# Moving 23 residual ("lo") tiles of a graph-network kernel from VectorE to GpSimd

**Trace summary.** How to read it: one execution, slowest core, us unless ns; L and a number is a source line. 1 busy time by engine, 2 the same in 40 slices (tenths; PEclk the granted TensorE clock), 3 DMA queues, 4 the chain that set the end, 5 groups by cost and what they waited for, 6 DMA issues and landing times.

```text
span 1261.6 us, 16312 instructions
## 1 busy us (share of the span) xinstructions
PE 1226.7 (97%) x6080; PEld 1022.0 (81%) x6080; DVE 977.8 (78%) x1262; ACT 891.6 (71%) x1474; POOL 124.6 (10%) x164
## 2 busy tenths in 40 slices
PE   5999999999999999999999999999998999999998
PEld 4888888888888887878887777888887888888886
DVE  6998777787777888998998978565647946449887
ACT  5777777777777888788887787565546735448774
POOL 1000000000000223203213211010101000000000
PEclk9999999999999999999999999999999999999999
DMA  8877777878878978999999989675756867658794
GB/s 284 296 293 290 282 269 277 290 267 296 302 285 292 342 290 295 324 343 333 334 331 327 335 309 334 243 290 201 250 185 234 320 229 297 251 215 318 277 390 167
DMA packets 116655, 362.17 MB, mean 287 GB/s; under 512 B 5728, under 2 KB 12640, under 8 KB 116576
## 3 DMA queue, kind: packets, MB, share of 16 engines
q1 hardware_dynamic: 112352, 359.03, 78.6%
q10 hardware_dynamic: 4224, 2.10, 0.6%
HBM read 291.90 MB, written 69.21 MB: 286 GB/s over the span
## 4 chain that ended last, share of the span: by engine, by line
PE 83%; DVE 8%; ACT 3%; POOL 2%; issue 1%; DMA 1%; SPq 0%; ACTq 0%; POOLq 0%; DVEq 0%
PE psP L1126 20%; PE psT L1126 11%; PE psP L1128 10%; PE psT L1172 8%; PE psQ L1126 6%; PE psT L1128 5%; PE psQ L1100 4%; PE psQ L1102 4%; PE psQ L1101 4%; PE psQ L1128 3%; PE psE L1137 2%; DVE lo L1012 2%; DVE lo L1041 2%; DVE stats L764 1%; DVE lo L888 1%
## 5 line engine op out<-in xcount | busy, mean ns | idle before, releaser
L1041 DVE TENSOR_TENSOR lo<-raw,hi 128x1024 fp32r<-128x1024 f32 x231 | 277.9, 1227 | 119.2 <-ACT hi L703 118.6
L703 ACT ACTIVATE hi<-raw 128x1024 fp32r<-128x1024 f32 x231 | 241.0, 1057 | 129.7 <-PE psP L1128 76.6
L888 DVE TENSOR_TENSOR lo<-stage,hi 128x1024 fp32r<-128x1024 f32 x128 | 156.2, 1220 | 70.3 <-ACT hi L598 69.4
L1126 PE MATMUL psP<-hi,h_hi 128*128 128x512 f32 x496 | 166.3, 416 | 4.4 <-DVE lo L1041 1.9
L828 DVE TENSOR_TENSOR lo<-raw,hi 128x1024 fp32r<-128x1024 f32 x128 | 155.7, 1217 | 6.0 <-ACT hi L564 6.0
L590 ACT ACTIVATE stage<-psT 128x512 f32<-128x512 f32 x256 | 148.9, 587 | 8.8 <-PE psT L1172 8.2
L1126 PE MATMUL psP<-lo,h_hi 128*128 128x512 f32 x496 | 154.1, 392 | 0.0
L1128 PE MATMUL psP<-hi,h_lo 128*128 128x512 f32 x496 | 153.1, 390 | 0.0
L1172 PE MATMUL psT<-ident,raw 128*128 128x128 f32 x1024 | 134.5, 274 | 13.3 <-DMA raw<-in_adj_dram 13.3
L598 ACT ACTIVATE hi<-stage 128x1024 fp32r<-128x1024 f32 x72 | 76.2, 1058 | 98.4 <-PE psQ L1102 98.1
L1172 PEld LDWEIGHTS psT<-ident,raw 128*128 128x128 f32 x1024 | 119.8, 141 | 29.6 <-issue 13.5
(11 more groups left out here) (194 smaller groups left out, 2008.6 us busy)
## 6 DMA issues: line engine op xcount, KB each, us to landing
raw<-adjT_scratch SPq DMA_DIRECT2D x144, 1024.0 KB, 5.1
raw<-in_adj_dram SPq DMA_DIRECT2D x124, 1024.0 KB, 7.6
adjT_scratch<-stage SPq DMA_DIRECT2D x64, 1024.0 KB, 5.4
keep<-in_adj_dram SPq DMA_DIRECT2D x4, 1024.0 KB, 11.5
keep<-adjT_scratch SPq DMA_DIRECT2D x3, 1024.0 KB, 4.8
out_dram<-x ACTq DMA_DIRECT2D x8, 256.0 KB, 4.5
acc<-adjT_scratch SPq DMA_DIRECT2D x1, 1024.0 KB, 8.3
x<-in_x_dram SPq DMA_DIRECT2D x2, 256.0 KB, 3.2
```

The lines of the kernel that those rows point to most:

```text
L703: act.activation(hi_at(place2(n)), tile2(n), ACT.Copy).then_inc(a_hi, 1)
L888: dve.tensor_tensor(lo_t, t_dst(q), f32(hi_t), ALU.subtract).then_inc(t_lo, 1)
L1041: dve.tensor_tensor(lo_at(place2(n)), tile2(n), f32(hi_at(place2(n))), ALU.subtract).then_inc(a_lo, 1)
L1126: pe.matmul(dst[:, b, :], wh, m[:, half[b]], start=opens, stop=False)
```

**Old kernel.**

- time, median of 3 runs: 1259.96 us (1258.78 to 1260.9)
- profiled execution, its own time: 1263.41 us
- its span: 1261.6 us
- PE busy: 1226.7 us (97%)
- DVE busy: 977.8 us (78%)
- ACT busy: 891.6 us (71%)
- Pool busy: 124.6 us (10%)
- granted PE clock: 0.998
- DVE busy, 500 to 520 us and 600 to 620 us: 19.62 and 19.95 of 20 us

**Task.**

```python
h = relu(layernorm(x)); x = x + norm_rows(adj) @ h @ W_in + norm_rows(adj.T) @ h @ W_out
h = relu(layernorm(x)); x = x + (adj.T @ h) / adj.sum(axis=0)[:, None]
h = relu(layernorm(x)); x = x + concatenate([h, adj @ h], axis=1) @ W2
h = relu(layernorm(x)); x1 = silu((adj @ h) @ W3 + b3); x = x + silu((adj @ x1) @ W3 + b3)
```

**Patch.** For 23 tile numbers (`LO_POOL`) the subtraction `lo = tile - hi` is issued by Pool instead of DVE: 15 of the natural pass (6 of its first chunk, 3 in each of the others), and 8 of the first two visits. They have a semaphore of their own, and PE and the loads wait for whichever engine made the tile. Pool runs them, in order, between its norm steps.

```diff
+        LO_POOL = [3, 7, 11, 22, 26, 30] + [oc * T + k for oc in range(1, SL) for k in (5, 11, 27)] \
+            + [T * SL + n for n in (5, 11, 21, 25, 38, 43, 53, 58)]
+        def dve_lo(N):
+            return N - pool_lo(N)
+        def pool_lo(N):
+            return sum(n < N for n in LO_POOL)
...
+            def lo_freed(N):
+                sp.wait_ge(a_lo, dve_lo(N))
+                if pool_lo(N):
+                    sp.wait_ge(a_lo_pool, pool_lo(N))
...
-                        sp.wait_ge(a_lo, oc * T + KEEP + 2 * (kk - NRAW) + 2)
+                        lo_freed(oc * T + KEEP + 2 * (kk - NRAW) + 2)
...
+            def tile_lo(N):
+                pool.wait_ge(a_hi, N + 1)
+                if N < T * SL:
+                    place, tile = PLACES1[N % T], tile1(N // T, N % T)
+                else:
+                    place, tile = place2(N - T * SL), tile2(N - T * SL)
+                pool.tensor_tensor(lo_at(place), tile, f32(hi_at(place)), ALU.subtract).then_inc(a_lo_pool, 1)
+            def tile_los(first, end):
+                for N in LO_POOL:
+                    if first <= N < end:
+                        tile_lo(N)
             slab(SL - 1)
+            tile_los(0, 15)
             for G in range(NG - 2, NG):
                 norm_shift(G % 2, LN1 + G)
+            tile_los(15, 24)
...
+            tile_los(24, T)
             for c in range(SL):
+                tile_los((c + 1) * T, (c + 1) * T + 15)
                 for i in range(2):
                     norm_shift(i, LN2 + 2 * c + i)
+                tile_los((c + 1) * T + 15, (c + 2) * T)
...
             for v in range(LAST2 + 1):
+                if v == 0:
+                    tile_los((SL + 1) * T, (SL + 1) * T + 14)
                 for i in range(2):
                     norm_shift(i, LN3 + 2 * v + i)
+                if v == 0:
+                    tile_los((SL + 1) * T + 14, (SL + 2) * T)
...
-                    dve.wait_ge(a_hi, oc * T + k + 1)
-                    dve.tensor_tensor(lo_at(PLACES1[k]), tile1(oc, k), f32(hi_at(PLACES1[k])),
-                                      ALU.subtract).then_inc(a_lo, 1)
+                    if oc * T + k not in LO_POOL:
+                        dve.wait_ge(a_hi, oc * T + k + 1)
+                        dve.tensor_tensor(lo_at(PLACES1[k]), tile1(oc, k), f32(hi_at(PLACES1[k])),
+                                          ALU.subtract).then_inc(a_lo, 1)
...
+            def lo_ready(N):
+                if N in LO_POOL:
+                    pe.wait_ge(a_lo_pool, pool_lo(N + 1))
+                else:
+                    pe.wait_ge(a_lo, dve_lo(N + 1))
...
-                    pe.wait_ge(a_lo, oc * T + k + 1)
+                    lo_ready(oc * T + k)
```

More of the change, by code:

```diff
@@ L144, in gnn_stack_kernel @@
         a_lo = sem("a_lo")
+        a_lo_pool = sem("a_lo_pool")
         a_used = sem("a_used")
@@ L421, in load_chunk @@
                     elif kk >= NRAW:
-                        sp.wait_ge(a_lo, oc * T + KEEP + 2 * (kk - NRAW) + 2)
+                        lo_freed(oc * T + KEEP + 2 * (kk - NRAW) + 2)
                     else:
-                        sp.wait_ge(a_lo, oc * T - T + KEEP + 2 * (kk + PAIRS - NRAW) + 2)
+                        lo_freed(oc * T - T + KEEP + 2 * (kk + PAIRS - NRAW) + 2)
                     load_pair(oc, kk)
@@ L457, in _ @@
                         load_visit_pair(EARLY_PAIR + e)
-                sp.wait_ge(a_lo, base(2) + freed)
+                lo_freed(base(2) + freed)
                 load_visit_pair(m)
@@ L1038, in _ @@
                         dve.wait_ge(ln_stats, LN3 + 2 * v + i + 1)
-                if n < len(TILES):
+                if n < len(TILES) and base(2) + n not in LO_POOL:
                     dve.wait_ge(a_hi, base(2) + n + 1)
@@ L1289, in _ @@
                         pe.wait_ge(hs_lo, split_count(p, k))
-                    pe.wait_ge(a_lo, base(2) + n + 1)
+                    lo_ready(base(2) + n)
                     if k // TS in both:
```

**After the run.** The kernel now needs 0.95% more time.

The changed kernel takes 1272.43 us (median of 4 runs, 1270.91 to 1273.73) against 1259.97 us (1258.78 to 1260.9): the ratio is 1.0095, with a 95% interval of 1.008 to 1.011. It is slower by some 12 us.

What follows compares the result with a forecast made beforehand. TensorE (PE) was taken to set the pace from about 500 to 800 us. About 5 us for late Pool tiles plus 2 us for odd late and pushed-back tiles, less some 3 us returned, gave 4 us slower: 1264 us, between 1256 and 1274.

Steps and rivals of the forecast that it cites:

- That DVE would not be relieved: DVE beside Pool's tiles: a Pool tile of 1,024 columns costs DVE about 1.5 us, more than the 1.22 us saved.
- What the relief is worth: TensorE's waits for lo after 480 us: the moved tiles return some 3 us of the 7.5 us.
- The term for DVE tiles pushed back: DVE's own lo tiles delayed: 2 us, together with the odd late one among 17 Pool tiles.
- the odd late tile: Among the 17 Pool tiles mostly in time, an odd late one: within 2 us shared with DVE tiles pushed back.
- The term for Pool's late tiles: Six Pool tiles with four places, natural pass, k from 20: 0.3 to 1.0 us late each, about 5 us.
- The sum: Whole kernel: about 5 us plus 2 us less some 3 us, 4 us slower, 1264 us.
- The rival way to 1255 us: Pool under 3 us a tile, mostly in DVE's gaps, most waits go: 1255 us; chance of faster 0.25.

**Why the direction was right and the reason for the size was not.**

**The main cause.** Pool's subtraction and DVE's exclude each other in time. At 610.70 us in the changed kernel a DVE lo that started 0.14 us behind a Pool tile of 2.48 us took 3.42 us in place of 1.22 and ended 1.08 us behind Pool's end. With the 23 tiles made by nobody the kernel took 1256.6 us; with only a Pool subtraction of constants put at the same 23 places, for which nobody waits, it took 1272.2 us. The changed kernel takes 1272.4. The contention is worth about 16 us; less the 3.3 us that the relief of DVE gives back, that is the 12.5 us lost. The trace before already had the pattern: a DVE lo begun at 593.29 us, while Pool's add of 592.39 to 594.23 was under way, ended at 595.32, 1.09 us behind Pool's end.

This agrees with the Trainium skill, SBUF — State Buffer, section "Who interferes with whom": a DVE instruction with two SBUF inputs contends with a GpSimd instruction that reads SBUF, not with one that only writes it. Both halves are seen here: the lo tiles of the natural pass took 1445 ns beside Pool's subtractions, and 1239 ns beside Pool's memsets, as against 1231 before. In its section "Summary: rules for kernel authors" the page says of such a pair that the second one to issue "fully blocks" until the first finishes; the trace agrees, with the 3.42 us and the end 1.08 us behind Pool's.

**That DVE would not be relieved: right.** From a Pool add of 512 columns that cost DVE 0.75 to 0.8 us, the prediction doubled to 1.5 us per Pool tile, over the 1.22 us it spares. Measured: DVE did 23 tiles less and was busy 7.3 us more, which by the 28.2 us spared makes (7.3 + 28.2) / 23 = 1.54 us a tile. Against the kernel in which nobody makes the tiles (953.4 us), it is (985.1 - 953.4) / 23 = 1.38.

**What the relief is worth: right.** The prediction gave back 3 us of the 7.5 us for which PE waited for lo. With the tiles made by nobody the kernel gained 3.3 us. PE is near its limit (97% busy), so even a free relief of 28 us of DVE work hardly shows.

**The term for DVE tiles pushed back: this step failed.** The prediction put it, together with the odd late tile, at 2 us in the sum. It had the loss per tile right, but used it only to say that DVE is not relieved, and gave what PE then waits for DVE's own tiles next to nothing. The loss comes in one piece, up to 2.2 us on one tile, and the tiles behind it in DVE's order are late as well. An estimate: a DVE lo is normally ready 1.06 + 1.22 + 0.3, about 2.6 us, after its place is freed, and 4.8 us when blocked for 2.2 us, past the 4.1 us that four places give. Five places give 5.5 us, and there it takes a DVE that is already behind: the lo at 610.70 us, held up after its predecessors had been held up by the Pool tile before, was ready 6.0 us after its place was free, and PE waited. Measured alone, with nobody waiting for Pool, this term was 15.9 us.

**The term for Pool's late tiles: not needed for the loss.** The prediction made it the main one, about 5 us for six tiles that go round four places, from an estimate of 3.0 to 3.7 us for a Pool tile. The tile took 2.78 us on average, and 2.35 to 2.57 where little held it up. With Pool only writing the tiles, the kernel took 1258.6 us at about 2.5 us each, 1.8 us over the one in which nobody made them, and 1264.9 us at about 3 us each, 8.7 over it. So 5 us lies within what lateness can cost by itself, and its size is open. But it does not come on top: in the changed kernel 7.7 us of PE's waits end in Pool's tile, yet an equal time is lost when nobody waits for Pool. The last wait is put down to whoever came last, not to what set the pace.

**The sum.** Forecast was 1264 us, between 1256 and 1274; measured 1272.4. The loss is three times the 4 us forecast. The 5 us for lateness and the 2 us for the rest stood where some 16 us of contention belonged, and it was luck that the time still fell 1.6 us inside the range. The rival way to 1255 us, a Pool tile under 3 us in DVE's gaps, had its first half come true (2.78 us) but had no room: over 504 to 745 us DVE was busy 219 of 241 us before, and even with nobody making the tiles the kernel took 1256.6 us.

**What to carry to other kernels.**

Before giving a two-input elementwise operation on SBUF to Pool, look in the trace for one place where Pool already reads beside a two-input DVE operation, and see whether DVE's one is longer by the time of the overlap. If it is, Pool's time is largely DVE's time: here a tile that costs DVE 1.22 us cost it 1.4 to 2.1 us when made on Pool. Price such a stall as a piece of up to Pool's whole duration against the slack of the ring, not as an average; and to test who is at fault, let the suspected engine work beside with nobody waiting for it, since a list of waits names the last to arrive.

**What the runs showed of the hardware beyond what was expected.**

- DVE operations that read PSUM and SBUF are not held up: the 128 x 128 updates of `x` from psE took 335 to 344 ns in all kernels; in the changed kernel the four at 510.43 us took 1.12 us in all, as elsewhere, while a Pool tile was under way. DVE's two-input subtraction of 512 columns in SBUF (h_lo from acc) rose from 681 to 914 ns on average.
- The exclusion works both ways: the longest of Pool's 23 tiles took 4.68 us, and 6.99 us where DVE made all tiles, against 2.35 at best. The longest stood beside two DVE lo tiles, at 508.16 us, that took no longer than usual (2.35 us for both): there it was Pool that waited.
- Pool's write-only operations took 0.955 us for 1024 columns and left DVE alone (1239 ns a lo).
- The price of lateness is steep: three memsets of 2.97 us in all gave 1264.9 us, and with 0.43 us less (the last one 526 in place of 953 ns) 1258.6. By ratios, 0.55% or 6.9 us (some 5 to 9) of the kernel for some 0.43 x 23 = 9.9 us of Pool.
- Blocked time counts as busy time. DVE's share stayed at 78% from before to after, and nothing on the page but the mean of its groups shows that it was held up for over 30 us (985.1 against 953.4 us for the same 1239 instructions).
